# The last two batches of a vision block: order of the attention waves, buffers of the 8-bit rows, and the last row maximum

## The chip, the cores and the metric

The kernel runs on one core of one Trainium2 chip. The metric is the device time of one execution in microseconds (us). The engines are TensorE (PE, matmul), VectorE (DVE), ScalarE (ACT), GpSimd (POOL) and SyncE (SP), whose queue issues every transfer here.

## The reference

For 16 batches of 128 tokens with 1024 channels the block computes three stages; the first (a state-space kernel evaluated as `h`, by exponentials and a contraction) and the layout of its rows are over long before the part that is changed.

```python
h = tok(x, ...)                                     # [16, 128, 1024]
n = layernorm(h)
q, k, v = n @ wq.T, n @ wk.T, n @ wv.T              # 32 heads of 32; rotary on q and k
p = softmax(where(causal, q k^T / sqrt(32), -1e30))
h = h + (p v) @ wo.T
n = layernorm(h)
amax = max(abs(n), axis=1)                          # one per row
iscale = amax / 127
q8 = clip(round(n / max(iscale, 1e-12)), -127, 127) # int8
h = h + (q8 @ qweight_t) * iscale * wscale + bias   # int32 product
```

## The kernel before

The tokens of a batch are the 128 partitions, so each stage of a batch is a few instructions over 512 or 1024 columns. f32 operands of the attention's products are split into two f16 halves, high and low (ScalarE copies the high half, GpSimd subtracts for the low one), and a product is three matmuls instead of one: a projection of 512 output columns takes 8 x 3 = 24 matmuls of 128x512, and the feed-forward product, in bf16 on 8-bit values, 8 for 512 columns.

Batches run in a software pipeline, and the order on each engine is written out by hand: the blocks `sync`, `gpsimd`, `vector`, `scalar` and `tensor` each list their calls, and semaphores tie them together. An engine works strictly in its own order. The loop `for i in range(1, LAST)` covers batches 1 to 14; behind it each engine has a written-out ending for batch 15 (`LAST`) and for what is left of 14 and 13. The change is in these endings.

Per batch `b` the names are these. The 32 heads go in 8 *waves* of four. `scores(b, hf)` makes the scores of four waves on TensorE; `maxima(b, w)` (VectorE, L1289 to L1293) masks them and finds the row maxima; `probabilities(b, w)` (ScalarE) takes the exponentials and their high half, `probabilities_low` (GpSimd, L1146) the low half, `probabilities_turned` (SP, L1005) transposes both by DMA into one of three buffers; `weigh(b, w)` (TensorE, L1607 to L1609) multiplies with the values, and `normalise(b, w)` (VectorE, L1301 and L1303) divides. `weigh` of a wave waits for `normalise` of two waves before. Four normalised waves make one half of the outputs: `outputs_high`, `outputs_low`, `outputs_turned` (SP, L1013), and then `projected(b, hf, ks)` (TensorE, L282) multiplies with the output weights; `ks` = first or second names the half of the *inputs* that it uses and `hf` the half of its columns, so that four calls of 12 matmuls make one batch. `residual` (VectorE, L1233 and L214) adds the result to the stream and collects mean and variance (L218), `inverse_root` (GpSimd, L243 and L246) makes the scale of the normalisation, `residual_normed` (L222) applies it, `row_largest` (L1250) finds the row's largest magnitude, `quantise` (L1254 to L1264) makes the 8-bit row, `quantised_turned` (SP, L1020; for the last batch in two halves, L1026) transposes it into `q8t`, `ffn(b, hf)` (TensorE, L1618) multiplies, `ffn_out` (VectorE, L1314 and L1319) scales and adds, `add_bias` (GpSimd, L1141) adds the bias, and `store` writes the batch out.

In the ending before, TensorE does for batch 15: waves 0 to 6, the first quarter of the output projection, wave 7, the feed-forward product of batch 13, the other three quarters of the projection, the feed-forward product of batch 14, and at last that of batch 15. All feed-forward products read one buffer `q8t`; the bank of batch 14's product is another than that of the others (`ffn_bank`).

## Time and profile before

| | |
|---|---|
| median of 3 runs | 965.25 us (964.23 to 966.33) |
| profiled execution: its time | 966.14 us |
| profiled execution: its span | 964.2 us |
| TensorE busy | 881.8 us, 91% |
| VectorE busy | 728.3 us, 76% |
| ScalarE busy | 491.7 us, 51% |
| GpSimd busy | 483.1 us, 50% |
| mean granted TensorE clock | 0.977 |

The span is the profiled execution from its first to its last instruction; its time is 1.94 us longer than that. The shares are means over the whole span. In the page's slices TensorE is 90% busy or more nearly throughout, and in the last three of the 40 slices (24.1 us each) its digits are 8, 6 and 4, while the granted clock reads 7 and 8 tenths in the last two. The stretch that the change touches is from about 897 us to the end at 964.2 us. Times in the rows below are microseconds from the start of the span.

### The profile page before, as it was taken

Reading aid. Unit: us, or ns where it says so; the run is one execution under the profiler, and the core shown is the slowest. Engines: PE = TensorE matmul, PEld = TensorE weight load, DVE = VectorE, ACT = ScalarE, POOL = GpSimd, SP = SyncE. Lnnn points to the kernel's source line nnn. Section 1 sums busy time; section 2 is a strip of 40 time slices with the busy share of each in tenths; the row PEclk is TensorE's granted clock in tenths of the full one; section 3 lists DMA queues with packets and bytes.
Section 4 is the critical chain, followed back from the end, with each engine's and each line's share of the span. In section 5 each row is a group of like instructions: output and inputs, shape, how many; then the busy total and the mean of one; then the engine's idle time right before and its main releaser. Section 6 shows DMA issues by size and latency. Waiting matters only on the chain.

```text
span 964.2 us, 18994 instructions
## 1 busy us (share of the span) xinstructions
PE 881.8 (91%) x6976; PEld 452.7 (47%) x6976; DVE 728.3 (76%) x1398; ACT 491.7 (51%) x1053; POOL 483.1 (50%) x531
## 2 busy tenths in 40 slices
PE   1557999999999998999999999999999999999864
PEld 0254565565544443444445444544454445444431
DVE  7999879976531676778777787787777876878775
ACT  6874547565422575545445455454554554555520
POOL 3173326566634354546465455564554646545641
PEclk9888999999999999999999999999999999999978
DMA  8944784666775979988888878878899889887952
GB/s 331 401 134 118 201 219 131 191 190 189 214 192 153 212 156 202 174 160 149 160 161 154 160 134 170 166 152 154 154 155 167 140 166 164 148 167 136 164 111 65
DMA packets 370939, 165.50 MB, mean 172 GB/s; under 512 B 324640, under 2 KB 353056, under 8 KB 370848
## 3 DMA queue, kind: packets, MB, share of 16 engines
q1 hardware_dynamic: 370848, 164.30, 78.4%
q8 instruction: 55, 0.90, 0.4%
q14 instruction: 36, 0.29, 0.1%
HBM read 50.87 MB, written 33.69 MB: 88 GB/s over the span
## 4 chain that ended last, share of the span: by engine, by line
PE 50%; DVE 10%; DMA 3%; ACT 3%; POOL 3%; issue 2%; SPq 1%; ACTq 0%; DVEq 0%
PE pj L282 39%; PE pj L1618 4%; DVE negmax L1291 2%; PE sc L1597 2%; DVE sc L1289 2%; DMA xt<-x_dram 1%; ACT pr L1475 1%; PE ops L282 1%; PE ops L1607 1%; POOL wt L1146 1%; PE ops L1609 1%; PE ops L1608 1%; DMA xs<-x_dram 1%; SPq L1005 1%; DVE wt L1328 1%
## 5 line engine op out<-in xcount | busy, mean ns | idle before, releaser
L282 PE MATMUL pj<-wt,xt 128*128 128x512 f16 x1440 | 323.6, 381 | 13.6 <-DMA xt<-xs 8.3
L1146 POOL TENSOR_TENSOR wt<-pr,wt 128x512 f16<-128x512 f32 x128 | 153.0, 1196 | 205.4 <-ACT wt L1479 205.4
L1475 ACT ACTIVATE pr<-sc,negmax 128x128 f32<-128x128 f32 x512 | 145.8, 368 | 211.7 <-DVE negmax L1293 211.6
L282 PEld LDWEIGHTS pj<-wt,xt 128*128 128x128 f16 x1440 | 137.8, 98 | 174.6 <-issue 10.5
L282 PE MATMUL pj<-wt,ot 128*128 128x512 f16 x768 | 176.6, 384 | 3.0 <-DVE wt L1328 2.9
L282 PE MATMUL pj<-wt,xs 128*128 128x512 f16 x768 | 173.0, 379 | 1.8 <-DMA xs<-x_dram 1.8
L1146 POOL TENSOR_TENSOR qs<-qr,qs 128x512 f16<-128x512 f32 x64 | 87.0, 1360 | 73.8 <-ACT qs L1468 69.2
L282 PEld LDWEIGHTS pj<-wt,ot 128*128 128x128 f16 x768 | 73.4, 99 | 88.9 <-issue 4.6
L282 PEld LDWEIGHTS pj<-wt,xs 128*128 128x128 f16 x768 | 72.3, 97 | 84.3 <-issue 2.0
L1291 DVE TENSOR_REDUCE negmax<-sc 128x4 f32<-128x512 f32 x128 | 88.5, 691 | 4.4
L1289 DVE TENSOR_TENSOR sc<-sc,cst 128x512 f32<-128x512 f32 x128 | 88.0, 687 | 4.6 <-PE sc L1597 4.1
L1269 DVE SCALAR_TENSOR_TENSOR qr<-pj,coef,sinp 128x256 f32<-128x256 f32 x64 | 30.7, 480 | 77.8 <-ACT sinp L1456 39.9
L1479 ACT ACTIVATE wt<-pr 128x512 f16<-128x512 f32 x128 | 80.6, 630 | 5.9 <-DMA wt<-wt 1.9
L243 POOL TENSOR_TENSOR st<-st,cst 128x1 f32<-128x1 f32 x128 | 37.5, 293 | 72.7 <-DVE st L218 65.0
L497 POOL TENSOR_TENSOR wt<-wt 128x1024 f16<-128x1024 f32 x24 | 54.3, 2271 | 33.3 <-ACT wt L754 33.3
L1618 PE MATMUL pj<-wf,q8t 128*128 128x512 bf16 x240 | 58.4, 389 | 6.3 <-DMA q8t<-wt 6.3
L1607 PE MATMUL ops<-vh,wt 128*128 128x33 f16 x512 | 52.3, 179 | 12.9 <-DVE o L1303 9.1
L847 PE MATMUL ps_k<-wf,fa 128*128 128x128 f32 x256 | 52.2, 287 | 9.2 <-DVE wt L531 9.2
L262 POOL TENSOR_TENSOR xs<-kl,xs 128x1024 f16<-128x1024 f32 x14 | 41.4, 2958 | 31.9 <-ACT xs L257 31.9
L1607 PEld LDWEIGHTS ops<-vh,wt 128*128 128x128 f16 x512 | 43.2, 96 | 27.3 <-DMA wt<-wt 7.6
L1609 PE MATMUL ops<-vh,wt 128*128 128x33 f16 x512 | 51.6, 178 | 0.0
L1608 PE MATMUL ops<-vl,wt 128*128 128x32 f16 x512 | 51.6, 177 | 0.0
(176 smaller groups left out, 1323.6 us busy)
## 6 DMA issues: line engine op xcount, KB each, us to landing
kl<-k_dram SPq DMA_DIRECT2D x22, 512.0 KB, 4.4
k_dram<-kst SPq DMA_DIRECT2D x32, 256.0 KB, 3.0
x_dram<-xs SPq DMA_DIRECT2D x14, 512.0 KB, 3.0
vh_dram<-vh SPq DMA_DIRECT2D x16, 264.0 KB, 2.7
vh<-vh_dram SPq DMA_DIRECT2D x32, 132.0 KB, 2.7
wt<-in_L_attn_wv SPq DMA_DIRECT2D x8, 512.0 KB, 7.3
wt<-in_L_attn_wk SPq DMA_DIRECT2D x8, 512.0 KB, 15.1
wt<-in_L_attn_wq SPq DMA_DIRECT2D x8, 512.0 KB, 9.0
```

The source lines that it names most:

```text
L282: last = pe.matmul(bank, a(k), wt[:, m, k, hf, part], start=(k, n) == (0, 0), stop=(k, n) == (NA - 1, 2))
L497: pool.tensor_tensor(dst[:, :, 1], staged(j).rearrange("p (f n) -> p f n", f=2), dst[:, :, 0], ALU.subtract).then_inc(tile_low, 1)
L847: last = pe.matmul(o, f[:, q % 2, h].rearrange("p c a -> p (c a)"), mags[:, q % 2, h].rearrange("p s t -> p (s t)"), start=f is fa, stop=f ...
L1146: pool.tensor_tensor(out_, full, high, ALU.subtract).then_inc(done, 1)
L1289: dve.tensor_tensor(s4, s4, mask.unsqueeze(1).to_broadcast([P, 4, P]), ALU.add).then_inc(masked, 1)
L1291: dve.tensor_reduce(negmax[:, w], s4, AX_X, ALU.max, negate=True).then_inc(max_found, 1)
L1475: last = act.activation(pr[:, g % 2, j], sc[:, w % 4, j], ACT.Exp, bias=negmax[:, w, j:j + 1])
L1479: act.activation(psp[:, g % 3, 0], pr[:, g % 2].rearrange("p j t -> p (j t)"), ACT.Copy).then_inc(ph_rdy, 1)
L1607: pe.matmul(oview[:, g % 2, at:at + HD + 1], pt[:, g % 3, 0, j], vh[:, h], start=True, stop=False)
L1608: pe.matmul(oview[:, g % 2, at:at + HD], pt[:, g % 3, 0, j], vl[:, h], start=False, stop=False)
L1609: last = pe.matmul(oview[:, g % 2, at:at + HD + 1], pt[:, g % 3, 1, j], vh[:, h], start=False, stop=True)
L1618: last = pe.matmul(ffn_bank(b, hf), q8t[:, k], wf[:, k, hf * HALF:(hf + 1) * HALF], start=k == 0, stop=k == NA - 1)
```

## The change

Nothing of what is computed changes. These are the edits:

- **TensorE, start of the ending:** `scores(15, 1)` stands between the two first-half calls of batch 14's projection instead of behind both.
- **VectorE:** `normalise(14, 5)` moves ahead of the rotation of the last keys. `maxima(15, 7)` is done ahead of `normalise(15, 2)`; both halves of `residual(14)` and `normalise` of waves 4 and 5 come ahead of `quantise(13)`, which stood before them.
- **Waves 3 to 7 of batch 15** stand in a row on ScalarE, GpSimd and SP, with the first half of the outputs behind wave 7 (before: behind wave 5). On TensorE the first quarter of the projection and batch 13's feed-forward product no longer stand around wave 7; all 48 matmuls of the projection follow in one piece, then the products of 13 and 14.
- **`keep_clock(bank, n)`** is new: `n` matmuls of 128x512 on old data whose results nobody reads. Six stand before and six behind `weigh(15, 6)`, eight and ten between batch 14's feed-forward product and batch 15's, the ten behind a wait for the first half of the last 8-bit row.
- **Buffers:** the turned 8-bit rows of batches 14 and 15 get places of their own in the key weights' memory, so `last_quantised_turned` no longer waits for batch 14's product, and batch 13's scale is kept in a column of its own, as is its product.
- **The last row maximum:** for batch 15 the largest magnitude is no longer searched in the normalised row, but from the smallest and largest value of the row before its normalisation (two `tensor_reduce` over 1024 columns, L1444 and L1445 of the new kernel), which are normalised like the row (2 columns) and reduced to one.
- **The outputs:** `ffn_out` of batches 13 and 14 (four halves) all stand behind the quantisation of batch 15 on VectorE; `store(13)` stands behind the last transposes on SP.

```diff
@@ -869,10 +870,14 @@
         rden = sb("rden", [P, 2, 4])
         coef = sb("coef", [P, 5])
         quant = sb("quant", [P, 3])
-        last_scale_of_ffn = sb("last_scale_of_ffn", [P, 1])[:]
+        extremes, extremes_rdy = sb("extremes", [P, 2]), sem("extremes_rdy")
+        last_scales_of_ffn = sb("last_scales_of_ffn", [P, 2])
         pt = wt[:, V, 1:4].rearrange("p b f r n -> p b (f r n)")[:, :, 0:2 * 4 * P].rearrange("p b (r j t) -> p b r j t", r=2, t=P)
         psp = wt[:, V, 4:7].rearrange("p b f r n -> p b (f r n)")[:, :, 0:2 * 4 * P].rearrange("p b (r n) -> p b r n", r=2)
         last_ot = wt[:, V, 7].rearrange("p f r n -> p (f r n)").rearrange("p (f r k t) -> p f r k t", f=2, r=2, t=P)
+        last_products = qs[:].rearrange("p a r n -> p (a r n)").bitcast(F32)
+        last_q8t = {LAST_Q8 + n: wt[:, K, n].rearrange("p f r n -> p (f r n)").bitcast(BF16)[:, 0:L].rearrange("p (k t) -> p k t", t=P)
+                    for n in range(2)}
         last_rows_out = wt[:, Q, 0].rearrange("p f r n -> p (f r n)").bitcast(F32)
         q8 = wt[:, V, 0, 0].rearrange("p r n -> p (r n)").bitcast(BF16)
         sc = ctx.enter_context(nc.psum_tensor("sc", [P, 4, 4, P], F32))
@@ -907,6 +912,10 @@
         FFN_ORDER = [(0, 1)] * NB
         FFN_ORDER[LAST - 1] = (1, 0)
+        def turned_q8(b):
+
+            return last_q8t[b] if b >= LAST_Q8 else q8t[:]
+
         def stream(b):
             return last_rows_out if b == LAST else (hb, kl)[b % 2]
@@ -1016,14 +1025,16 @@
             def quantised_turned(b):
                 sp.wait_ge(q8_rdy, b + 1)
-                need(sp, f_full, 2 * b)
-                sp.dma_start_transpose(q8t[:], q8).then_inc(q8_turned, 16)
+                if b < LAST_Q8:
+                    need(sp, f_full, 2 * b)
+                else:
+                    sp.wait_ge(k_full3, 2 * NB)
+                sp.dma_start_transpose(turned_q8(b), q8).then_inc(q8_turned, 16)
             def last_quantised_turned(hf):
                 sp.wait_ge(last_q8[hf], 1)
-                sp.wait_ge(f_full, 2 * LAST)
-                sp.dma_start_transpose(q8t[:, 4 * hf:4 * hf + 4], hs_(q8, hf)).then_inc(last_q8_turned[hf], 16)
+                sp.dma_start_transpose(turned_q8(LAST)[:, 4 * hf:4 * hf + 4], hs_(q8, hf)).then_inc(last_q8_turned[hf], 16)
             def last_stored(hf):
@@ -1114,17 +1125,15 @@
             probabilities_turned(LAST, 3)
             load_values(LAST, 1)
             load_residual(LAST)
-            for w in range(4, 6):
+            for w in range(4, WAVES):
                 probabilities_turned(LAST, w)
             outputs_turned(LAST, 0)
-            for w in range(6, WAVES):
-                probabilities_turned(LAST, w)
             quantised_turned(LAST - 2)
             outputs_turned(LAST, 1)
-            store(LAST - 2)
             quantised_turned(LAST - 1)
             for hf in range(2):
                 last_quantised_turned(hf)
+            store(LAST - 2)
             store(LAST - 1)
             for hf in range(2):
                 last_stored(hf)
...
@@ -1306,8 +1313,8 @@
             def ffn_out(b, hf):
                 place, n = FFN_ORDER[b].index(hf), 2 * b + FFN_ORDER[b].index(hf) + 1
-                product_ = qr[:, hf] if b == LAST - 1 else hs_(tmp, hf)
-                factor = last_scale_of_ffn if b == LAST - 1 else quant[:, 1:2]
+                product_ = {LAST - 2: hs_(last_products, hf), LAST - 1: qr[:, hf]}.get(b, hs_(tmp, hf))
+                factor = last_scales_of_ffn[:, b - LAST + 2:b - LAST + 3] if b in (LAST - 2, LAST - 1) else quant[:, 1:2]
                 if b == 0 and hf == 0:
                     dve.wait_ge(rows_in, 32)
                 dve.wait_ge(f_full, n)
@@ -1402,9 +1409,10 @@
             residual(LAST - 2, 1)
             for w in range(2):
                 maxima(LAST, w)
+            normalise(LAST - 1, 5)
             keys_rotated(LAST, 1)
             maxima(LAST, 2)
-            for w in range(5, WAVES):
+            for w in range(6, WAVES):
                 normalise(LAST - 1, w)
             maxima(LAST, 3)
             residual_normed(LAST - 2)
@@ -1412,32 +1420,40 @@
             normalise(LAST, 0)
             maxima(LAST, 4)
             normalise(LAST, 1)
-            for w in range(5, 7):
+            for w in range(5, WAVES):
                 maxima(LAST, w)
             for w in range(2, 4):
                 normalise(LAST, w)
-            maxima(LAST, 7)
+            for hf in range(2):
+                residual(LAST - 1, hf)
+            for w in range(4, 6):
+                normalise(LAST, w)
             quantise(LAST - 2)
-            residual(LAST - 1, 0)
-            normalise(LAST, 4)
-            residual(LAST - 1, 1)
-            for w in range(5, WAVES):
+            dve.tensor_copy(last_scales_of_ffn[:, 0:1], quant[:, 1:2]).then_inc(ffn_scale_rdy, 1)
+            for w in range(6, WAVES):
                 normalise(LAST, w)
-            for hf in range(2):
-                ffn_out(LAST - 2, hf)
-            dve.wait_ge(out_rdy, LAST - 1)
+            dve.wait_ge(ffn_scale_rdy, 1)
             residual_normed(LAST - 1)
             row_largest(LAST - 1)
             quantise(LAST - 1)
-            dve.tensor_copy(last_scale_of_ffn, quant[:, 1:2]).then_inc(ffn_scale_rdy, 1)
+            dve.tensor_copy(last_scales_of_ffn[:, 1:2], quant[:, 1:2]).then_inc(ffn_scale_rdy, 1)
             for hf in range(2):
                 residual(LAST, hf)
-            dve.wait_ge(ffn_scale_rdy, 1)
-            ffn_out(LAST - 1, 1)
+            dve.wait_ge(ffn_scale_rdy, 2)
+            dve.wait_ge(k_turned, 16 * 2 * NB)
+            dve.tensor_reduce(extremes[:, 0:1], stream(LAST)[:], AX_X, ALU.max).then_inc(extremes_rdy, 1)
+            dve.tensor_reduce(extremes[:, 1:2], stream(LAST)[:], AX_X, ALU.min).then_inc(extremes_rdy, 1)
+            dve.wait_ge(extremes_rdy, 2)
+            normed(dve, LAST, 1, extremes[:], extremes[:]).then_inc(extremes_rdy, 1)
             residual_normed(LAST)
-            row_largest(LAST)
+            dve.wait_ge(extremes_rdy, 3)
+            linked(dve.tensor_reduce(quant[:, 0:1], extremes[:], AX_X, ALU.max, apply_absolute_value=True), 5 * LAST + 1)
+            dve.wait_ge(x2_rdy, NB)
             quantise(LAST)
-            ffn_out(LAST - 1, 0)
+            for hf in range(2):
+                ffn_out(LAST - 2, hf)
+            for hf in FFN_ORDER[LAST - 1]:
+                ffn_out(LAST - 1, hf)
             for hf in range(2):
                 ffn_out(LAST, hf)
...
@@ -1615,9 +1629,14 @@
                 if b == 0:
                     pe.wait_ge(w8_rdy, NA)
                 for k in ks:
-                    last = pe.matmul(ffn_bank(b, hf), q8t[:, k], wf[:, k, hf * HALF:(hf + 1) * HALF], start=k == 0, stop=k == NA - 1)
+                    last = pe.matmul(ffn_bank(b, hf), turned_q8(b)[:, k], wf[:, k, hf * HALF:(hf + 1) * HALF], start=k == 0, stop=k == NA - 1)
                 if NA - 1 in ks:
                     last.then_inc(f_full, 1)
+
+            def keep_clock(bank, n):
+
+                for _ in range(n):
+                    pe.matmul(bank, wt[:, K, 2, 0, 0, 0:P], wt[:, K, 2, 0, 0], start=True, stop=True)
             oview = ops[:].rearrange("p b k t -> p b (k t)")
@@ -1711,28 +1730,35 @@
             for w in range(5, WAVES):
                 weigh(LAST - 1, w)
             pe.wait_ge(k_rot, 2 * NB)
-            for hf in range(2):
-                projected(LAST - 1, hf, first)
+            projected(LAST - 1, 0, first)
             scores(LAST, 1)
+            projected(LAST - 1, 1, first)
             for w in range(2):
                 weigh(LAST, w)
             projected(LAST - 1, 0, second)
             weigh(LAST, 2)
             projected(LAST - 1, 1, second)
-            for w in range(3, 7):
+            pe.wait_ge(p_rdy, WAVES * LAST + 6)
+            for w in range(3, 6):
                 weigh(LAST, w)
-            pe.wait_ge(p_rdy, WAVES * LAST + 6)
-            projected(LAST, 0, first)
+            keep_clock(score_bank(0), 6)
+            weigh(LAST, 6)
+            keep_clock(score_bank(0), 6)
             weigh(LAST, 7)
-            for hf in range(2):
-                pe.wait_ge(op_taken, 2 * (LAST - 1) + hf + 1)
-                ffn(LAST - 2, hf)
-            projected(LAST, 1, first)
-            for hf in range(2):
-                projected(LAST, hf, second)
-            pe.wait_ge(p_rdy, WAVES * NB)
-            for hf in FFN_ORDER[LAST - 1]:
-                ffn(LAST - 1, hf)
+            for part in (first, second):
+                for hf in range(2):
+                    projected(LAST, hf, part)
+            for b in (LAST - 2, LAST - 1):
+                for hf in FFN_ORDER[b]:
+                    if b == LAST - 2:
+                        pe.wait_ge(op_taken, 2 * (LAST - 1) + hf + 1)
+                    else:
+                        pe.wait_ge(p_rdy, WAVES * NB)
+                    ffn(b, hf)
+            pe.wait_ge(o_normed, WAVES * NB)
+            keep_clock(oview[:, 0], 8)
+            pe.wait_ge(last_q8[0], 1)
+            keep_clock(oview[:, 0], 10)
             for part in range(2):
                 pe.wait_ge(last_q8_turned[part], 16)
                 for hf in range(2):
```

VectorE from the maxima of wave 7 on, before:

```order
L1289 TENSOR_TENSOR sc<-sc,cst 128x512
L1291 TENSOR_REDUCE negmax<-sc 128x4
L1293 TENSOR_SCALAR negmax<-negmax 128x4
L1254 TENSOR_SCALAR quant<-quant 128x1
L1255 TENSOR_SCALAR quant<-quant 128x1
L1256 RECIPROCAL quant<-quant 128x1
L1263 TENSOR_SCALAR tmp<-tmp,quant 128x1024
L1264 TENSOR_SCALAR wt<-tmp 128x1024
L1233 SCALAR_TENSOR_TENSOR hb<-pj,coef,hb 128x512
L214 BN_STATS st<-hb 128x6
L1301 RECIPROCAL rden<-ops 128x4
L1303 TENSOR_TENSOR o<-ops,rden 128x4x32
```

and now, behind the two `normalise` (waves 2 and 3) that follow the maxima:

```order
L1240 SCALAR_TENSOR_TENSOR hb<-pj,coef,hb 128x512
L215 BN_STATS st<-hb 128x6
L1240 SCALAR_TENSOR_TENSOR hb<-pj,coef,hb 128x512
L215 BN_STATS st<-hb 128x6
L219 BN_AGGR st<-st 128x2
L1308 RECIPROCAL rden<-ops 128x4
L1310 TENSOR_TENSOR o<-ops,rden 128x4x32
L1308 RECIPROCAL rden<-ops 128x4
L1310 TENSOR_TENSOR o<-ops,rden 128x4x32
L1261 TENSOR_SCALAR quant<-quant 128x1
L1262 TENSOR_SCALAR quant<-quant 128x1
L1263 RECIPROCAL quant<-quant 128x1
```

The three small rows and the two of 1024 columns (`quantise(13)`) stood ahead of both `residual` halves and of wave 4's division; now they stand behind both and behind waves 4 and 5. At the end of TensorE's order, from the last rows of wave 7 on (`ops<-vh,wt` is the weighing, `sc<-wt` the output projection, `<-wf,` a feed-forward product), before:

```order
L1607 MATMUL ops<-vh,wt 128x33
L1608 MATMUL ops<-vl,wt 128x32
L1609 MATMUL ops<-vh,wt 128x33
L1618 MATMUL pj<-wf,q8t 128x512 x16
L282 MATMUL sc<-wt 128x512 x36
L1618 MATMUL sc<-wf,q8t 128x512 x16
L1618 MATMUL pj<-wf,q8t 128x512 x16
```

and now:

```order
L1621 MATMUL ops<-vh,wt 128x33
L1622 MATMUL ops<-vl,wt 128x32
L1623 MATMUL ops<-vh,wt 128x33
L283 MATMUL sc<-wt 128x512 x48
L1632 MATMUL pj<-wf,q8t 128x512 x16
L1632 MATMUL sc<-wf,wt 128x512 x16
L1639 MATMUL ops<-wt 128x512 x18
L1632 MATMUL pj<-wf,wt 128x512 x16
```

The three quarters of the projection (x36) have become the whole of it (x48) and stand directly behind wave 7; batch 13's product (`pj`) stands behind them, and 18 matmuls that nobody reads stand ahead of the last product. VectorE from the last mean and variance on, before:

```order
L218 BN_AGGR st<-st 128x2
L1314 SCALAR_TENSOR_TENSOR qr<-sc,last_scale_of_ffn,wsc 128x512
L1319 TENSOR_TENSOR hb<-hb,qr 128x512
L222 TENSOR_SCALAR tmp<-wt,st 128x1024
L1250 TENSOR_REDUCE quant<-tmp 128x1
L1254 TENSOR_SCALAR quant<-quant 128x1
L1255 TENSOR_SCALAR quant<-quant 128x1
L1256 RECIPROCAL quant<-quant 128x1
L1260 TENSOR_SCALAR tmp<-tmp,quant 128x512
L1261 TENSOR_SCALAR wt<-tmp 128x512
L1260 TENSOR_SCALAR tmp<-tmp,quant 128x512
L1261 TENSOR_SCALAR wt<-tmp 128x512
```

and now:

```order
L219 BN_AGGR st<-st 128x2
L1444 TENSOR_REDUCE extremes<-wt 128x1
L1445 TENSOR_REDUCE extremes<-wt 128x1
L223 TENSOR_SCALAR extremes<-extremes,st 128x2
L223 TENSOR_SCALAR tmp<-wt,st 128x1024
L1450 TENSOR_REDUCE quant<-extremes 128x1
L1261 TENSOR_SCALAR quant<-quant 128x1
L1262 TENSOR_SCALAR quant<-quant 128x1
L1263 RECIPROCAL quant<-quant 128x1
L1267 TENSOR_SCALAR tmp<-tmp,quant 128x512
L1268 TENSOR_SCALAR wt<-tmp 128x512
```

The reduction of the normalised row (`L1250`, 1024 columns) has become two reductions ahead of the normalisation and one over two columns behind it, and one half of batch 14's output (`L1314`, `L1319`) is gone from between.

## Rows read from the trace of the kernel before

**Rows 1.** Timeline, TensorE: start us, us, engine, line, operation, count [idle before <-releaser].
```profile
902.26 0.18 PE L1607 MATMUL ops<-vh,wt 128*128 128x33 f16 x1 [3.84 <-DVE o L1303]
...
909.53 0.85 PE L1597 MATMUL sc<-kt,qt 32*128 32x128 f16 x48
910.31 0.19 PE L1607 MATMUL ops<-vh,wt 128*128 128x33 f16 x1
...
920.08 0.19 PE L1607 MATMUL ops<-vh,wt 128*128 128x33 f16 x1 [2.98 <-DMA wt<-wt]
...
921.38 0.21 PE L1607 MATMUL ops<-vh,wt 128*128 128x33 f16 x1 [0.84 <-DMA wt<-wt]
...
925.41 0.19 PE L1607 MATMUL ops<-vh,wt 128*128 128x33 f16 x1 [3.51 <-DVE o L1303]
...
925.74 5.28 PE L282 MATMUL sc<-wt 128*128 128x512 f16 x12
...
934.62 7.93 PE L282 MATMUL sc<-wt 128*128 128x512 f16 x36
```

**Rows 2.** Windows: us, busy us (instructions) by engine, TensorE's granted clock, DMA share, GB/s.
```profile
902.20:909.60 7.40, 7.34 (x42) 3.09 (x46) 5.25 (x9) 3.59 (x10) 6.57 (x6) 0.77 0.91 132
917.00:925.40 8.40, 1.08 (x28) 0.80 (x25) 7.96 (x15) 3.95 (x11) 4.38 (x4) 0.72 1.00 153
925.40:930.80 5.40, 5.39 (x24) 2.06 (x25) 2.15 (x7) 0.00 (x0) 1.69 (x7) 0.50 0.31 59
```

**Rows 3.** Timeline, VectorE, same columns as group 1.
```profile
899.29 0.48 DVE L1269 SCALAR_TENSOR_TENSOR qr<-pj,coef,sinp 128x256 f32<-128x256 f32 x1 [0.92 <-ACT sinp L1456]
...
911.29 0.69 DVE L1289 TENSOR_TENSOR sc<-sc,cst 128x512 f32<-128x512 f32 x1
...
913.24 0.69 DVE L1289 TENSOR_TENSOR sc<-sc,cst 128x512 f32<-128x512 f32 x1
...
920.04 1.74 DVE L1263 TENSOR_SCALAR tmp<-tmp,quant 128x1024 f32<-128x1024 f32 x1
...
931.36 0.18 DVE L1301 RECIPROCAL rden<-ops 128x4 f32<-128x4 f32 x1 [3.67 <-PE ops L1609]
...
944.11 0.21 DVE L218 BATCH_NORM_AGGREGATE st<-st 128x2 f32<-128x12 f32 x1
...
947.44 0.81 DVE L222 TENSOR_SCALAR tmp<-wt,st 128x1024 f32<-128x1024 f32 x1
948.28 1.22 DVE L1250 TENSOR_REDUCE quant<-tmp 128x1 f32<-128x1024 f32 x1
...
950.11 0.84 DVE L1260 TENSOR_SCALAR tmp<-tmp,quant 128x512 f32<-128x512 f32 x1
...
958.82 0.75 DVE L1314 SCALAR_TENSOR_TENSOR tmp<-pj,quant,wsc 128x512 f32<-128x512 f32 x1 [5.17 <-PE pj L1618]
...
961.00 0.69 DVE L1319 TENSOR_TENSOR wt<-wt,tmp 128x512 f32<-128x512 f32 x1
```

**Rows 4.** Chain that ended last, 930 to 965 us: start us, us, what.
```profile
951.44 2.44 DMA q8t<-wt
...
953.93 4.87 PE pj L1618 x12
```

**Rows 5.** Timeline, GpSimd, same columns as group 1.
```profile
946.37 0.19 POOL L246 TENSOR_TENSOR st<-st 128x1 f32<-128x1 f32 x1
948.33 2.34 POOL L1141 TENSOR_TENSOR wt<-wt,bia 128x1024 f32<-128x1024 f32 x1 [1.77 <-DVE tmp L222]
```

**Rows 6.** Tile kt (turned keys), 890 to 965 us: its transpose and its landing.
```profile
L997 SPq DMA_TRANSPOSE kt<-qs x1: 1232/1232/1232, 902.7 to 902.7; - x1
...
DMA to landing us min/median/max: 3.2/3.2/3.2
```

**Rows 7.** Tile osp (attention outputs before turning), 915 to 965 us, the same.
```profile
L1013 SPq DMA_TRANSPOSE wt<-osp x2: 1232/1236/1241, 919.6 to 933.8; - x2
...
DMA to landing us min/median/max: 3.0/3.9/4.8
```


## What it will do to the time: the prediction

> **What bounds the kernel now.** I read the chain of waits for the last 60 us first, then the timelines of TensorE and VectorE side by side, then TensorE's clock by stretch, and at last the landings of the transposes. The change touches only the ending, so a gain can only come from there. The reader is to see an alternation: no engine is busy throughout, each waits for another.
>
> Three stretches show it. Wave 6 of batch 15 is weighed at 925.4 after 3.51 us of idle TensorE, released by VectorE [rows 1], which had batch 13's quantisation and half of batch 14's residual ahead of the division that TensorE needed. Around it TensorE had little to do (busy 1.08 of 8.4 us) and its granted clock fell to half: the mean of 917.0 to 925.4 is 0.72, that of 925.4 to 930.8 is 0.50 [rows 2]. So the first 12 projection matmuls took 5.28 us, 0.44 each, and the 36 later ones 7.93 us, 0.22 each [rows 1]. These are the two levels, 1.2 and 2.4 GHz. The last mean and variance are ready at 944.11 + 0.21 = 944.3 [rows 3]; I call this moment S. From S the chain is serial: the normalised row from 947.44, its maximum (1.22), three small operations, the 8-bit row, a transpose of 2.44 us at 951.44, 12 matmuls in 4.87 us at half clock at 953.93, and the outputs from 958.82 [rows 3, 4]. The last output operation ends at 961.00 + 0.69 = 961.7, S + 17.4 [rows 3], and the span 2.5 us later.
>
> The sum has two terms: how much earlier S comes, and how much shorter the way from S to the end is.
>
> **Term 1, the start.** Moving batch 14's division of wave 5 costs nothing: it takes some 0.4 us in the 0.92 us in which VectorE waited for ScalarE before the rotation [rows 3]. It frees TensorE, which stood 3.84 us until 902.26 for it [rows 1]. Now the first 12 projection matmuls can run once the rotation is done, about 900.2 to 902.8. The scores need the turned keys, issued at 902.7 and landing 3.2 us later, 905.9 [rows 6], where before they began at 909.53 [rows 1]. But this frees no maxima: on VectorE they stand behind the division of wave 0, and wave 0 is now weighed behind the scores (0.85) and 12 more matmuls. At full clock that is 905.9 + 0.85 + 2.6 = 909.4, at half clock 912.1; before it was 910.31 [rows 1]. Which? Before, the idle time of 3.84 us was followed by a mean clock of 0.77 over 7.4 us [rows 2], that is 0.23 x 7.4 / 0.5 = 3.4 us at half, a loss of 1.7. The new gap, 902.8 to 905.9, is nearly as long, so I take the same 1.7: wave 0 at 911.0, which is 0.7 later than before (bounds 0.9 earlier to 1.8 later).
>
> **Term 1, waves 4 to 7.** Before, wave 4 went from its mask at 911.29 to the weighing at 920.08, wave 5 from 913.24 to 921.38 [rows 1, 3]. These steps are unchanged, so they come at 920.8 and 922.1. On VectorE one maximum with a division takes 1.95 (913.24 - 911.29). Four maxima with three divisions are 3 x 1.95 + 1.5 = 7.4 from 912.0, so to 919.4; the two residual halves 2 x (0.75 + 0.7) + 0.2 = 3.1, to 922.5; waves 4 and 5 0.4 each, to 923.3. Wave 6 then no longer waits for VectorE. What is late next is TensorE's own filling work: 6 matmuls from 922.6 are 1.3 us at full or 2.6 us at half clock. After a stretch as empty as before I take half: 925.2, wave 6 to 925.7, six more 1.3 to 2.6, wave 7 at 927.0 to 928.3. Its probabilities need a buffer that wave 4's transpose frees at 920.8. Copy, difference and transpose are a part of the 8.8 us of wave 4 less 1.5 for its maximum, so they land by 928.1 at the latest. I take wave 7 at 927.5. Batch 13's quantisation, now behind wave 5, ends by 926 or 927: 1.74 us for a 1024-column multiplication beside GpSimd, 0.81 for one alone [rows 3], twice, and small operations. It doesn't delay wave 7's division at 928.
>
> **Term 1, the projection.** Before, 2.4 us passed from that division (931.36) to the issue of its transpose (933.8) [rows 3, 7]. The landing takes 3.0 to 4.8 [rows 7]; with nothing beside it I take 3.0: 928.0 + 2.4 + 3.0 = 933.4. The first 24 matmuls fill 928 to 933.3, since the filling matmuls and these make more than the 5.28 us of unbroken work after which the clock rose before [rows 1, 2]. The other 24 take to 933.4 + 5.3 = 938.7. From the end of the last projection (942.55) to S was 1.8 us, so S = 940.5, against 944.3: 3.8 us earlier. It is what the product of batch 13 (16 x 0.22 = 3.5) and the cold burst (12 x 0.22 = 2.6) no longer put ahead of it, less the later start. Bounds: 939.3 (wave 0 and both fillings warm) to 943.5 (wave 0 at 912.1, landing 4.8).
>
> **Term 2, from S to the end.** Two reductions of 1.22 [rows 3] end at S + 2.5. The root, which ended at S + 2.3 before (946.37 + 0.19 [rows 5]), is hidden by them. Two columns 0.2, the row 0.8: S + 3.5 (before 947.44 + 0.81 = S + 3.9, since half of an output of batch 14 stood ahead). The maximum over two columns replaces 1.22 by some 0.16, and three small operations 0.6: S + 4.2. One would now count a half multiplication of 0.5 and a subtraction of 0.45, 8-bit row at S + 5.2. But the rows say otherwise: GpSimd's bias, released by the normalised row, ran 948.33 to 950.67 [rows 5], and the half multiplication that began at 950.11 ended at 950.95, 0.28 after it, having taken 0.84 us [rows 3]. Now the bias runs S + 3.5 to S + 5.9, and VectorE arrives at S + 4.2, so I end the multiplication at S + 6.2 and the first 8-bit half at S + 6.6 (before S + 7.1). Bounds: S + 5.2 to S + 6.8.
>
> The Trainium skill (SBUF — State Buffer, section "Who interferes with whom") says just this of `tensor_scalar` beside GpSimd: "Whoever issues first gets the shared pair for the whole instruction; the other fully blocks (not throttle)". The trace agrees (0.84 us, ended with GpSimd's). By the rule most of what the new maximum saves is waited away; without it term 2 would be 1.0 larger.
>
> The transpose (2.44 [rows 4]) lands at S + 9.0. TensorE meanwhile does 16 + 16 + 8 + 10 = 50 matmuls of 0.22 from S - 1.8, 11 us, to S + 9.2: the filling is just covered and not free, and it decides if any of it is cold. Being busy since 928, TensorE runs the last 12 in 2.65 instead of 4.87: S + 11.9. Yet VectorE is later. After the second 8-bit half (S + 7.4) it has four output halves of batches 13 and 14 at (961.69 - 958.82) / 2 = 1.43 each [rows 3], 5.7 us, to S + 13.1. There the outputs of batch 15 begin, where before it was S + 14.5. So this term is 1.4. The warm clock is worth no more than the part up to VectorE's queue. I take off 0.1 because the stores of batches 13 and 14 (512 KB each) are now issued behind the last transposes, the second beside the last ones: 1.3. The added waits hold nobody: the one on SP for the keys' product is over since 900, TensorE's for wave 5's exponentials stands ahead of a weighing that needs them transposed anyway, and behind its wait for the last 8-bit row stand only filling and the product of that row. Bounds 0.5 (a cold filling) to 2.6 (nothing blocked).
>
> **Sum.** 3.8 + 1.3 = 5.1 us from the profiled execution's 966.14: 961.0. That execution is 0.9 above the median of its runs, so against 965.25 I expect 960.3.
>
> **The rivals.**
>
> *Warm all through.* The gap at 903 is shorter than the old one; if the clock does not fall there, wave 0 comes at 909.4 and everything 1.6 earlier, and if the bias does not block VectorE 1.0 more is saved. For it: the new gap is 0.7 us shorter than the 3.84 of before. Against it: the mean clock of 0.77 behind that one [rows 2] and the 0.84 us [rows 3]. Time 957 to 958.
>
> *The gain stays in the waits.* Wave 0 at 912.1, both fillings at half clock, the output transpose landing after 4.8 us: S at 943.5, and with the ten matmuls behind the last 8-bit row cold, term 2 at 0.5. Gain 1.3: 964.
>
> *Slower: the clock stays low.* The place is the 48 projection matmuls. If twelve filling matmuls between waits don't raise the clock, the projection costs 0.44 instead of 0.22 each. From 23 cold ones (5.1 / 0.22) the gain is gone; at all 48 with their followers on TensorE the end comes at 971. For it: small bursts in 917.0 to 925.4 left the clock at half. Against it: 5.28 us of unbroken cold work were enough before, so it costs 2.6 us, not 10.6.
>
> *The edit does nothing,* because another wait is the last: excluded for wave 6, which VectorE alone held; for the maximum of extremes it is nearly what I expect (0.5 of 1.2 us).
>
> **The numbers.** Forecast case 0.60 (958 to 962.5); warm 0.17; gain in the waits 0.15; slower 0.08. What a measurement can tell from no change is 0.2%, 1.9 us: faster is below 963.3, slower above 967.2. The forecast and the warm case are faster, the third case is split half and half: faster 0.85, within 0.2% 0.08, slower 0.07. The range 957.2 to 963.6 leaves out the slower case, the top of the third and the tip of the warm one, about 2 in 10.
>
> **What would show it.** Right: in the new profile wave 6 follows its filling matmuls with no wait for VectorE; wave 0 near 911; the 48 matmuls in one piece ending near 939 at clock 1.00; the half multiplication of the last row over 1 us long and ending with GpSimd's bias; the last outputs start when VectorE's queue, not TensorE, lets them. Wrong: a granted clock of 0.5 beyond 931, TensorE idle ahead of wave 7 for VectorE, or the last product waiting for filling matmuls by more than half a microsecond.

## The result, and the profile after

The changed kernel takes 958.64 us in the median of five runs (956.51 to 963.32), the kernel before 965.67 in five beside them; the ratio is 0.9942 with a 95% interval of 0.9924 to 0.9959. The forecast was 960.3 with a range of 957.2 to 963.6. A second set of six runs of the same kernel gave 0.9923 (0.9902 to 0.9945).

The profiled execution of the changed kernel happens to be the longest of its five: 963.32 us, span 961.5. Its gain over the profiled execution of before is 2.8 us, not 7. The profile's page shows no reason for this, the timeline does: the first mask of batch 15, ahead of which nothing was changed, stands at 897.8 us, against 895.2 before. From here on I therefore count from that mask, M, and call what lies behind it the *ending*. The ending takes 961.5 - 897.8 = 63.7 us, against 964.2 - 895.2 = 69.0 before: 5.3 us shorter.

First TensorE's timeline after (start us, us, engine, line, operation, count, idle before and what ended it); it answers to [rows 1].

```profile
908.90 1.21 PE L1611 MATMUL sc<-kt,qt 32*128 32x128 f16 x48 [2.21 <-ACT pr L1491]
910.05 4.03 PE L283 MATMUL pj<-wt,ot 128*128 128x512 f16 x12
...
925.03 2.72 PE L1639 MATMUL sc<-wt 128*128 128x512 f16 x6
...
927.93 2.32 PE L1639 MATMUL sc<-wt 128*128 128x512 f16 x6
930.09 0.18 PE L1621 MATMUL ops<-vh,wt 128*128 128x33 f16 x1
...
930.40 5.34 PE L283 MATMUL sc<-wt 128*128 128x512 f16 x24
936.13 5.35 PE L283 MATMUL sc<-wt 128*128 128x512 f16 x24 [0.39 <-DMA wt<-osp]
...
948.23 4.05 PE L1639 MATMUL ops<-wt 128*128 128x512 f16 x18
952.28 3.63 PE L1632 MATMUL pj<-wf,wt 128*128 128x512 bf16 x16
```

The scores of waves 4 to 7 start at 908.90, M + 11.1 (before M + 14.3), after a wait for ScalarE's exponentials, and the 12 matmuls behind them take 4.03 us, partly at half clock. Around wave 6, weighed between them, the two groups of filling matmuls (`L1639`) took 2.72 and 2.32 us; wave 7 is weighed at 930.09. The 48 projection matmuls run in two pieces with 0.39 us between them, in which the second half of the outputs had not landed, and from 930.40 on the engine is hardly idle, the 18 filling matmuls at 948.23 (4.05 us) included, up to the last product, which now takes 3.63 us instead of 5.72.

The windows of the same kernel (busy us and instructions of each engine, then the granted clock, DMA share and GB/s), which answer to [rows 2]:

```profile
908.90:914.20 5.30, 5.30 (x72) 2.72 (x73) 1.54 (x2) 0.52 (x1) 3.46 (x2) 0.68 0.93 114
922.90:929.60 6.70, 5.30 (x47) 2.42 (x46) 5.39 (x17) 1.28 (x3) 5.11 (x10) 0.50 1.02 161
930.40:956.00 25.60, 25.11 (x120) 10.90 (x116) 21.18 (x35) 0.63 (x1) 7.53 (x10) 1.00 0.23 54
```

The clock is at 1.2 GHz from wave 4's weighing through the first filling and most of the second (0.50 up to 929.60), and at 2.4 GHz from the projection on (1.00), where before it was at half for the first 12 projection matmuls and for most of the last product [rows 2, 4].

VectorE after, which answers to [rows 3]:

```profile
906.51 1.07 DVE L1300 TENSOR_SCALAR negmax<-negmax 128x4 f32<-128x4 f32 x1
...
914.46 0.18 DVE L1308 RECIPROCAL rden<-ops 128x4 f32<-128x4 f32 x1 [3.99 <-PE ops L1623]
...
926.67 0.75 DVE L1270 TENSOR_SCALAR tmp<-tmp,quant 128x1024 f32<-128x1024 f32 x1
...
930.59 0.18 DVE L1308 RECIPROCAL rden<-ops 128x4 f32<-128x4 f32 x1 [1.95 <-PE ops L1623]
...
943.03 0.21 DVE L219 BATCH_NORM_AGGREGATE st<-st 128x2 f32<-128x12 f32 x1
943.16 1.19 DVE L1444 TENSOR_REDUCE extremes<-wt 128x1 f32<-128x1024 f32 x1
944.26 1.21 DVE L1445 TENSOR_REDUCE extremes<-wt 128x1 f32<-128x1024 f32 x1
...
945.80 0.81 DVE L223 TENSOR_SCALAR tmp<-wt,st 128x1024 f32<-128x1024 f32 x1
...
947.29 2.03 DVE L1267 TENSOR_SCALAR tmp<-tmp,quant 128x512 f32<-128x512 f32 x1
...
956.10 0.74 DVE L1321 SCALAR_TENSOR_TENSOR tmp<-pj,quant,wsc 128x512 f32<-128x512 f32 x1
...
958.27 0.69 DVE L1326 TENSOR_TENSOR wt<-wt,tmp 128x512 f32<-128x512 f32 x1
```

and GpSimd after, which answers to [rows 5]:

```profile
905.29 2.27 POOL L1155 TENSOR_TENSOR wt<-pr,wt 128x512 f16<-128x512 f32 x2
...
945.31 0.20 POOL L247 TENSOR_TENSOR st<-st 128x1 f32<-128x1 f32 x1
946.69 2.35 POOL L1150 TENSOR_TENSOR wt<-wt,bia 128x1024 f32<-128x1024 f32 x1 [1.19 <-DVE tmp L223]
```

VectorE stands still for 3.99 us until wave 0 is weighed (914.46) and for 1.95 us for wave 7 (930.59). The last mean and variance, S, are there at 943.03 + 0.21 = 943.24. The root ends at 945.51 and the second of the two reductions at 945.47. The bias runs 946.69 to 949.04, and the scaling of the first half row, issued at 947.29, takes 2.03 us and ends 0.28 behind the bias. Batch 15's outputs start at 956.10 = S + 12.9 and end at 958.96 = S + 15.7.

### The profile page after: what moved, and what is told of

Its sections match the earlier page's. It is cut to its first block, busy times and chain, and to the rows that moved or that the text cites. A ratio compares the mean times of both kernels' runs of the same rounds, so it can differ in the third digit from the quotient of the medians.

```text
span 961.5 us, 19059 instructions
## 1 busy us (share of the span) xinstructions
PE 888.7 (92%) x7006; PEld 456.9 (48%) x7006; DVE 730.2 (76%) x1402; ACT 492.0 (51%) x1053; POOL 485.2 (50%) x531
## 4 chain that ended last, share of the span: by engine, by line
PE 43%; DVE 13%; DMA 4%; POOL 4%; ACT 4%; issue 2%; SPq 2%; ACTq 0%; DVEq 0%
PE pj L283 34%; PE pj L1632 3%; DVE negmax L1298 2%; DVE sc L1296 2%; DMA xs<-x_dram 2%; ACT pr L1491 2%; DMA xt<-x_dram 1%; PE sc L1611 1%; POOL wt L1155 1%; PE ops L283 1%; PE ops L1621 1%; SPq L1014 1%; DVE hb L1326 1%; PE ops L1623 1%; ACT wt L1495 1%
## 5 line engine op out<-in xcount | busy, mean ns | idle before, releaser
L244 POOL TENSOR_TENSOR st<-st,cst 128x1 f32<-128x1 f32 x128 | 38.2, 298 | 71.6 <-DVE st L219 64.0
L1632 PE MATMUL pj<-wf,q8t 128*128 128x512 bf16 x224 | 52.7, 379 | 0.0
L848 PE MATMUL ps_k<-wf,wt 128*128 128x128 f32 x256 | 52.3, 288 | 0.0
## 6 DMA issues: line engine op xcount, KB each, us to landing
wt<-in_L_attn_wk SPq DMA_DIRECT2D x8, 512.0 KB, 15.1
```

The lines of the kernel that those rows point to most:

```text
L848: last = pe.matmul(o, f[:, q % 2, h].rearrange("p c a -> p (c a)"), mags[:, q % 2, h].rearrange("p s t -> p (s t)"), start=f is fa, stop=f ...
L1632: last = pe.matmul(ffn_bank(b, hf), turned_q8(b)[:, k], wf[:, k, hf * HALF:(hf + 1) * HALF], start=k == 0, stop=k == NA - 1)
```

## The experiments

The kernels from no filling to quantise first are the changed kernel with one thing altered; bias last has three edits, and less filling is bias last with a fourth. For each, one execution was traced. The table has the median and the ratio of all runs of it to runs of the kernel before on the same chip, and from the traced execution the times of M (from the start of the span), of wave 0 and wave 7 being weighed and of S (all three from M), and of batch 15's outputs and the end (both from S). The ending is S plus the end. The four kernels from no filling to early mask ran on one chip (where the kernel before took 965.50 in eleven runs); the row "changed, again" and the three from front undone to quantise first on another (963.70 in seventeen); the row "before, again" and the last two on a third (964.45 in eleven). So the ratios compare better than the medians. Each has five or six runs, product 13 first twelve.

| kernel | median us | ratio (95%) | M | wave 0 | wave 7 | S | outputs | end | ending |
|---|---|---|---|---|---|---|---|---|---|
| before | 965.25 | | 895.2 | 15.1 | 35.6 | 49.1 | 14.5 | 19.9 | 69.0 |
| before, again | 963.71 (one run) | | 892.8 | 15.7 | 35.9 | 49.3 | 14.5 | 19.8 | 69.2 |
| changed | 958.64 | 0.9942 (0.9924 to 0.9959) | 897.8 | 16.1 | 32.3 | 45.4 | 12.9 | 18.3 | 63.7 |
| changed, again | 957.02 | 0.9923 (0.9902 to 0.9945) | 890.6 | 14.5 | 31.0 | 44.1 | 12.9 | 18.2 | 62.4 |
| no filling | 958.99 | 0.9930 (0.9914 to 0.9945) | 894.8 | 14.5 | 29.1 | 44.5 | 13.4 | 18.7 | 63.2 |
| old maximum | 956.95 | 0.9917 (0.9903 to 0.9931) | 891.5 | 15.8 | 31.1 | 44.2 | 12.7 | 18.1 | 62.2 |
| late bias | 957.63 | 0.9927 (0.9910 to 0.9945) | 893.2 | 15.6 | 33.1 | 46.2 | 12.9 | 18.3 | 64.5 |
| early mask | 956.35 | 0.9905 (0.9889 to 0.9920) | 892.1 | 14.9 | 29.7 | 42.9 | 12.9 | 18.3 | 61.1 |
| front undone | 958.09 | 0.9937 (0.9913 to 0.9961) | 895.8 | 16.0 | 31.3 | 44.5 | 12.9 | 18.2 | 62.7 |
| product 13 first | 961.77 | 0.9974 (0.9960 to 0.9989) | 893.0 | 14.7 | 32.0 | 48.9 | 13.1 | 18.4 | 67.2 |
| quantise first | 957.97 | 0.9937 (0.9913 to 0.9960) | 894.6 | 15.9 | 33.4 | 46.6 | 12.9 | 18.2 | 64.8 |
| bias last | 954.63 | 0.9894 (0.9871 to 0.9918) | 895.2 | 14.5 | 28.7 | 42.0 | 10.8 | 16.2 | 58.2 |
| less filling | 956.70 | 0.9918 (0.9897 to 0.9938) | 895.5 | 14.7 | 29.1 | 45.1 | 10.8 | 16.1 | 61.2 |

### Is the ending what changed, and by how much?

The changed kernel was run again unaltered:

> The changed kernel, unaltered, so that its part from the first mask of batch 15 to the end is read from a second execution beside the variants. In the profiled executions so far the part ahead of that mask, which the change does not touch, took 891.5 to 897.8 us. Theory (that scatter is the clock of the unchanged part, and the ending is worth 5 to 6.5 us): the ending again takes 62 to 64 us against 69.0 before, whatever the start shows. Rival (the ending itself scatters as much as the whole): an ending outside 61.5 to 65.

and the kernel before as well, in one more execution:

> The kernel before, unaltered, for a second reading of its ending. Theory: from the first mask of batch 15 to the end 68 to 71 us (69.0 in the first reading), against 62.3 and 63.7 in the changed kernel's two, while the part ahead of it scatters. Rival: the 69.0 was an unusual one, and the ending is 66 to 67.

M came at 890.6 and 892.8, the endings at 62.4 and 69.2 us. So the part ahead of M scatters by 7.3 us over the thirteen traces (890.6 to 897.8) in code that is the same in all, and the ending gained 5.3 and 6.8 us (69.0 - 63.7, 69.2 - 62.4), 6.1 in the mean. Both endings lie where the theories put them, and the rivals fail. That the scatter ahead of M is the clock's is not shown: the means of the granted clock over the span, 0.980 with M at 890.6 and 0.981 with M at 895.8 (front undone), do not go with it. In the two executions of the changed kernel the start of the scatter can be read: the mean and variance that stand at 276.3 and 275.5 us are followed by those of the next stage at 387.6 and 383.7. What sets them apart there stays open.

The ending scatters too, and more than these two traces show. The kernels called old maximum and late bias differ from the changed kernel only behind S, so four traces in the table share all their code up to S: there S is at M + 44.1 to 46.2, and wave 7 is weighed 15.2 to 17.4 us behind wave 0. A single trace of a variant says something about S only where it leaves this range. One stretch is much steadier: from wave 7's weighing to S all four take 13.1 us (13.5 in both traces of before).

### The projection and batch 13's product

```diff
-            for part in (first, second):
-                for hf in range(2):
-                    projected(LAST, hf, part)
-            for b in (LAST - 2, LAST - 1):
...
+            for hf in range(2):
+                pe.wait_ge(op_taken, 2 * (LAST - 1) + hf + 1)
+                ffn(LAST - 2, hf)
+            for part in (first, second):
+                for hf in range(2):
+                    projected(LAST, hf, part)
```

> The changed kernel with batch 13's feed-forward product between wave 7 and the output projection, so that the projection waits for it. Theory (taking this product of 3.45 us out from ahead of the projection is the largest single term): S comes 3.5 to 4.7 us later, nothing is gained behind S because VectorE's queue decides there, and the kernel is 3.5 to 4.5 us slower than the changed one, about 962.5. Rival (the projection's second half waits for the output transpose and hides it): less than 1.5 us slower.

TensorE's timeline of this kernel:

```profile
926.09 3.61 PE L1632 MATMUL pj<-wf,q8t 128*128 128x512 bf16 x16 [0.72 <-DMA q8t<-wt]
929.54 10.52 PE L283 MATMUL sc<-wt 128*128 128x512 f16 x48
```

The product (3.61 us) waited 0.72 us for its 8-bit row and pushed the 48 matmuls behind it. S comes at M + 48.9, 3.5 and 4.8 us later than in the two traces of the changed kernel and 2.7 beyond the range above. From wave 7 to S it is 16.9 us instead of the steady 13.1, 3.8 more, and the median, 961.77, is 3.1 and 4.8 us above those of the changed kernel (4.8 on the same chip). Of the 6.1 us this is the largest single part: a product that nothing waits for was standing ahead of the chain that sets the end. From S on nothing is given back (18.4 against 18.3): the last product starts later here, at S + 10.3, but VectorE's queue hides that, and the outputs come 0.2 us later (13.1 against 12.9).

### The filling

```diff
-            keep_clock(score_bank(0), 6)
             weigh(LAST, 6)
-            keep_clock(score_bank(0), 6)
...
-            pe.wait_ge(o_normed, WAVES * NB)
-            keep_clock(oview[:, 0], 8)
-            pe.wait_ge(last_q8[0], 1)
-            keep_clock(oview[:, 0], 10)
```

> The changed kernel without any of its 30 filling matmuls (none around wave 6, none ahead of the last product). Theory (filling pays where it stands ahead of the 48 projection matmuls): waves 6 and 7 are weighed up to 1 us earlier, but the 48 matmuls begin at half clock for 3 to 5 us, 1.5 to 2.5 us lost; at the end the last product begins at S + 9.0 partly cold and ends 0 to 2.2 us later, of which VectorE's queue hides 1.0. Together 1 to 3 us slower than the changed kernel, so 959.6 to 961.6 in the median. Rival (filling only delays wave 7, and VectorE hides the rest): within 0.5 us of the changed kernel or faster.

```profile
922.57 0.21 PE L1621 MATMUL ops<-vh,wt 128*128 128x33 f16 x1 [2.02 <-DMA wt<-wt]
...
923.86 0.21 PE L1621 MATMUL ops<-vh,wt 128*128 128x33 f16 x1 [0.77 <-DMA wt<-wt]
...
925.18 12.33 PE L283 MATMUL sc<-wt 128*128 128x512 f16 x48 [0.80 <-DMA wt<-osp]
...
948.30 5.31 PE L1632 MATMUL pj<-wf,wt 128*128 128x512 bf16 x16 [3.89 <-DMA wt<-wt]
```

Here the rival came nearer: 958.99 us, within 0.4 us of the changed kernel's first median, ratios 0.9930 against 0.9942 and 0.9923. Without the filling, wave 7 is weighed 14.6 us behind wave 0 instead of 16.2 and 16.5. The projection then takes 12.33 us instead of 11.1 with its gap (930.40 to 941.48), since its first part is at half clock: 48 at 0.22 would be 10.5, so 1.8 us are lost. From wave 0 to S the kernel without filling needs 30.0 us, the changed one 29.3 and 29.7: the filling around wave 6 costs almost what it brings. The four traces with the changed kernel's code up to S give 28.4 to 30.6 for this stretch, so one trace can't tell the two apart.

What the filling does on either side is clearer. From wave 7 to S the kernel without it takes 15.4 us instead of the 13.1 of all four. Of these 2.3 us, 1.3 are the projection itself (12.33 instead of 11.1) and 1.0 is that it starts 1.3 us behind wave 7 instead of 0.3, since the turned first half of the outputs has not landed (0.80 us idle, released by `osp`). Against that, wave 7 comes 14.6 us behind wave 0, below the 15.2 to 17.4 with filling. At the end the last product takes 5.31 us instead of 3.63, and the outputs start at S + 13.4 instead of 12.9: of 1.7 us there 0.5 show. That the end group helps by this half a microsecond is seen in the trace alone; the medians can't tell it.

### GpSimd's bias and the new maximum

```diff
-            dve.tensor_reduce(extremes[:, 0:1], stream(LAST)[:], AX_X, ALU.max).then_inc(extremes_rdy, 1)
-            dve.tensor_reduce(extremes[:, 1:2], stream(LAST)[:], AX_X, ALU.min).then_inc(extremes_rdy, 1)
...
             residual_normed(LAST)
+            row_largest(LAST)
```

> The changed kernel with the last row's maximum searched in the normalised row again (one reduction over 1024 columns behind the normalisation), all else as changed. Theory (GpSimd's bias holds up the scaling of the 8-bit row): the normalised row comes at S + 3.1 instead of S + 3.4, the bias ends at S + 5.5, the reduction and the small operations at S + 5.0, and the half scaling ends 0.3 behind the bias, at S + 5.8, earlier than in the changed kernel (S + 6.1). So the same time or 0.3 us faster than the changed kernel. Rival (the reductions count with their length): the 8-bit row comes 1 us later and the kernel is 0.5 to 1 us slower than the changed one.

VectorE of this kernel, and GpSimd beside it:

```profile
938.03 0.81 DVE L223 TENSOR_SCALAR tmp<-wt,st 128x1024 f32<-128x1024 f32 x1 [2.40 <-POOL st L247]
938.88 1.22 DVE L1257 TENSOR_REDUCE quant<-tmp 128x1 f32<-128x1024 f32 x1
...
940.71 0.85 DVE L1267 TENSOR_SCALAR tmp<-tmp,quant 128x512 f32<-128x512 f32 x1
```

```profile
938.92 2.34 POOL L1150 TENSOR_TENSOR wt<-wt,bia 128x1024 f32<-128x1024 f32 x1 [1.03 <-DVE tmp L223]
```

With the old maximum the scaling is issued 1.0 us later relative to S (S + 5.1 instead of 4.1), but it takes 0.85 us instead of 2.03 and ends 0.3 us behind the bias again (941.56 against 941.26). It is over at S + 5.9 instead of S + 6.1. The outputs begin at S + 12.7 instead of 12.9, and the median, 956.95, is no higher than the changed kernel's. The theory holds: beside this bias the maximum from the extremes gains nothing, since the time that it saves is spent waiting for GpSimd.

```diff
             inverse_root(pool, LAST, 1)
+            pool.wait_ge(last_q8[1], 1)
             add_bias(LAST)
```

> The changed kernel, but GpSimd adds the last bias only once both halves of the last 8-bit row are written. Theory: the first half scaling takes 0.5 instead of 2.03 us, the 8-bit halves come at S + 5.0 and S + 5.9, 1.5 us earlier; then TensorE's 18 filling matmuls end last, at S + 9.0, and VectorE's additions of batches 13 and 14 (two operands in SBUF) run beside the bias. If the bias does not hold these up, batch 15's outputs start at S + 11.9 instead of S + 12.9: 1 us faster than the changed kernel. If it holds them up as it did the scaling, each for as long as it runs: the same time as the changed kernel or up to 1 us slower. Rival (no hold-up by GpSimd at all, the 2.03 us has another cause): the half scaling stays at 2 us.

```profile
943.48 0.49 DVE L1268 TENSOR_SCALAR tmp<-tmp,quant 128x512 f32<-128x512 f32 x1
...
945.20 0.74 DVE L1322 SCALAR_TENSOR_TENSOR qs<-pj,last_scales_of_ffn,wsc 128x512 f32<-128x512 f32 x1
945.98 2.28 DVE L1327 TENSOR_TENSOR kl<-kl,qs 128x512 f32<-128x512 f32 x1
948.18 0.74 DVE L1322 SCALAR_TENSOR_TENSOR qs<-pj,last_scales_of_ffn,wsc 128x512 f32<-128x512 f32 x1
```

```profile
945.36 2.35 POOL L1150 TENSOR_TENSOR wt<-wt,bia 128x1024 f32<-128x1024 f32 x1 [3.68 <-DVE wt L1269]
```

The scaling takes 0.49 us. The hold-up has moved: the addition of two SBUF operands issued at 945.98 takes 2.28 us instead of 0.69 and ends only behind the bias (948.26, the bias at 947.71), while the scaling with one operand in PSUM at 945.20, during which the bias began, took its ordinary 0.74. The outputs stay at S + 12.9. This is the "same time" branch of the expectation. The ratio, 0.9927, is between the two of the changed kernel. That this trace has a late S (46.2) belongs to the waves ahead of it, which this edit does not touch.

### VectorE's order around waves 0 to 7

```diff
-            normalise(LAST, 0)
             maxima(LAST, 4)
+            normalise(LAST, 0)
             normalise(LAST, 1)
```

> The changed kernel with the maxima of wave 4 ahead of the division of wave 0 on VectorE. Theory (the earlier scores of waves 4 to 7 were not used because VectorE stood at wave 0's division, 3.99 us idle): wave 4's mask starts right behind the scores, 4 us earlier, and waves 5 to 7 1.5 us earlier; S comes 1 to 1.5 us earlier and the time is 1 to 1.5 us shorter than the changed kernel's. Rival (filling, projection and transposes set the pace of waves 6 and 7): no more than 0.3 us.

```profile
904.75 0.70 DVE L1296 TENSOR_TENSOR sc<-sc,cst 128x512 f32<-128x512 f32 x1
...
907.41 0.18 DVE L1308 RECIPROCAL rden<-ops 128x4 f32<-128x4 f32 x1 [0.18 <-PE ops L1623]
...
908.25 0.69 DVE L1296 TENSOR_TENSOR sc<-sc,cst 128x512 f32<-128x512 f32 x1
```

Wave 4's mask comes at M + 12.7 instead of 17.1 and 15.4, the masks of waves 6 and 7 0.7 to 2.4 us earlier, and S at M + 42.9, 2.5 and 1.3 us earlier. The ratio is 0.9905, the lowest of the single edits, against 0.9942 and 0.9923. Its S lies 1.2 us below the lowest of the four traces of the changed kernel's code, and a second trace with the same code up to S (bias last, below) has 42.0. The theory holds: the earlier scores were there, and VectorE's order had left them unused. In the total time the gain is less sure, since the interval of the ratio (0.9889 to 0.9920) overlaps that of the changed kernel's second set.

```diff
-            normalise(LAST - 1, 5)
             keys_rotated(LAST, 1)
             maxima(LAST, 2)
-            for w in range(6, WAVES):
+            for w in range(5, WAVES):
...
-            projected(LAST - 1, 0, first)
+            for hf in range(2):
+                projected(LAST - 1, hf, first)
             scores(LAST, 1)
-            projected(LAST - 1, 1, first)
```

> The changed kernel with the front of the ending as before: the scores of waves 4 to 7 behind both first-half projections of batch 14, and the division of batch 14's wave 5 behind the key rotation. Theory (the earlier scores gained nothing, since VectorE waits for wave 0's weighing): wave 0 is weighed 15.1 us behind the first mask as before, where the changed kernel showed 16.1, and the time is that of the changed kernel or up to 1 us less. Rival (the front edits are part of the gain): 1 us or more slower.

```profile
903.21 7.91 PE L283 MATMUL pj<-wt,ot 128*128 128x512 f16 x24
```

Wave 0 is weighed at M + 16.0, the median is 958.09 and the ending 62.7 us. Wave 0 and the ending lie between the two of the changed kernel, the ratio (0.9937) between its 0.9923 and 0.9942. So no gain of the two front edits by themselves shows. The value expected for wave 0 (15.1) missed, because the 24 matmuls took 7.91 us here instead of 7.03: how many of them fall to half clock differs from execution to execution, and the same is seen in the changed kernel's two traces (wave 0 at M + 16.1 and 14.5).

```diff
-            for hf in range(2):
-                residual(LAST - 1, hf)
-            for w in range(4, 6):
-                normalise(LAST, w)
             quantise(LAST - 2)
             dve.tensor_copy(last_scales_of_ffn[:, 0:1], quant[:, 1:2]).then_inc(ffn_scale_rdy, 1)
+            residual(LAST - 1, 0)
+            normalise(LAST, 4)
+            residual(LAST - 1, 1)
+            normalise(LAST, 5)
```

> The changed kernel with batch 13's quantisation ahead of both residual halves and of waves 4 and 5's divisions on VectorE, as before. Theory (VectorE's order only mattered while wave 6 waited for nothing else; now the filling and wave 7's transpose set wave 7): wave 6 0.5 to 1 us later, wave 7 and the time 0 to 1 us later. Rival (this order is what brought the gain): 2 to 3.5 us slower.

The median is 957.97, 0.7 us below the changed kernel's first and 0.9 above its second; in the trace wave 7 is 17.5 us behind wave 0, against 16.2 and 16.5. Wave 6 is 15.2 us behind wave 0, against 13.6 and 13.7: 1.5 later, where the theory said 0.5 to 1. Wave 7 is thus 1.0 to 1.3 us late, a little over the theory (0 to 1) and short of the rival (2 to 3.5). But 17.4 and S at 46.2 stand in the late bias kernel too, which has this order unaltered (here 17.5 and 46.6), so neither trace nor median separates this edit from none. What the trace does show is that TensorE did not wait for VectorE ahead of wave 6: VectorE had divided wave 4 by 923.91, while the first filling matmuls ran until 925.9. Why the old order cost more in the old kernel, where the projection's first quarter and not filling stood behind wave 6, is argued and was not run.

### The early mask, a later bias and less filling together

The edits, shortened (waits and signals are left out):

```diff
-            normalise(LAST, 0)
             maxima(LAST, 4)
+            normalise(LAST, 0)
...
             inverse_root(pool, LAST, 1)
+            pool.wait_ge(last_q8[1], 1)
             add_bias(LAST)
...
-                ffn_out(LAST - 2, hf)
+            for b, hf in waiting:                    # the four halves of batches 13 and 14: all scalings ...
+                dve.scalar_tensor_tensor(out=product_, in0=ffn_bank(b, hf), ...)
+            for b, hf in waiting:                    # ... then all additions
+                dve.tensor_tensor(hs_(stream(b), hf), hs_(stream(b), hf), product_, ALU.add)
...
-            keep_clock(oview[:, 0], 10)
+            keep_clock(oview[:, 0], 3)
```

> The changed kernel with three edits: wave 4's maxima ahead of wave 0's division; GpSimd's last bias only after both last 8-bit halves, with VectorE's four scalings of batches 13 and 14 (one operand in PSUM) ahead of their four additions (two operands in SBUF), so that the bias runs beside the scalings; 3 instead of 10 filling matmuls behind the last 8-bit row. Theory (GpSimd holds up VectorE's copying and two-operand forms and not the scalings): S as in the run with wave 4's maxima first, the last product starts at S + 7.6, batch 15's outputs at S + 11.2 instead of S + 12.9, the end at S + 16.6: 1.6 us less than that run, ratio to the kernel before about 0.989. Rival (the scalings are held up too): outputs at S + 13, no gain over that run.

VectorE, GpSimd and TensorE of this kernel:

```profile
941.25 0.49 DVE L1268 TENSOR_SCALAR tmp<-tmp,quant 128x512 f32<-128x512 f32 x1
...
942.98 1.40 DVE L1459 SCALAR_TENSOR_TENSOR qs<-pj,last_scales_of_ffn,wsc 128x512 f32<-128x512 f32 x2
944.30 1.40 DVE L1459 SCALAR_TENSOR_TENSOR qr<-sc,last_scales_of_ffn,wsc 128x512 f32<-128x512 f32 x2
945.61 1.28 DVE L1466 TENSOR_TENSOR kl<-kl,qs 128x512 f32<-128x512 f32 x2
...
948.02 0.74 DVE L1322 SCALAR_TENSOR_TENSOR tmp<-pj,quant,wsc 128x512 f32<-128x512 f32 x1
```

```profile
943.14 2.36 POOL L1150 TENSOR_TENSOR wt<-wt,bia 128x1024 f32<-128x1024 f32 x1 [3.68 <-DVE wt L1269]
```

```profile
942.18 2.54 PE L1651 MATMUL ops<-wt 128*128 128x512 f16 x11
944.71 3.63 PE L1644 MATMUL pj<-wf,wt 128*128 128x512 bf16 x16
```

The bias (943.14 to 945.50) lies beside the four scalings, which keep their length (1.40 us for each two, in steps of 0.7), and the additions behind it too. The last product starts at S + 7.5 and the outputs at S + 10.8 instead of 12.9; the end is at S + 16.2. With the early mask the ending is 58.2 us, 10.8 less than before, and the median 954.63, ratio 0.9894 (0.9871 to 0.9918). The theory holds in the trace, and the outputs came 0.4 us earlier than it said. The 1.6 us over the kernel with the early mask alone can't be read from the total times (0.9894 against 0.9905, with intervals that overlap). By an estimate, up to 0.9 of the 2.1 us at the outputs needs the shorter filling: with all 18 matmuls (4.05 us) from S + 5.0 the last product would start at S + 9.0, and its first 12 matmuls at 0.22 us would end at S + 11.7. The last maximum, too, may be worth something here: the scaling is no longer held up (issued at S + 4.1, 0.49 us), so the 1.0 us by which the extremes bring it forward may count. No kernel with the old maximum and the late bias was run.

```diff
-            keep_clock(score_bank(0), 6)
+            keep_clock(score_bank(0), 4)
             weigh(LAST, 6)
-            keep_clock(score_bank(0), 6)
+            keep_clock(score_bank(0), 2)
```

> The run before this one with 4 and 2 instead of 6 and 6 filling matmuls around wave 6. Theory (filling costs on wave 7 about what it gives the projection): within 0.7 us of that run. Rival (any filling is worth its time only if it is enough to raise the clock before the projection): 1 to 2 us slower, with the projection's first matmuls at half clock.

```profile
920.71 1.87 PE L1651 MATMUL sc<-wt 128*128 128x512 f16 x4
...
923.87 1.02 PE L1651 MATMUL sc<-wt 128*128 128x512 f16 x2
...
926.21 12.62 PE L283 MATMUL sc<-wt 128*128 128x512 f16 x48 [0.98 <-DMA wt<-osp]
```

Against that run: 956.70 us, 2.1 slower in the median, with intervals that overlap (0.9897 to 0.9938 against 0.9871 to 0.9918). In the trace all six fillings and the start of the projection are at half clock and the 48 matmuls take 12.62 us instead of 10.53. The rival's mechanism is what the trace shows: S is at M + 45.1, against 42.9 and 42.0 in the two traces with this early mask and six and six, and wave 7 to S takes 15.9 us against 13.1 and 13.3. But the groups of six ran at full clock throughout in that other trace (1.46 us for six), so that a part of the difference can be when the clock fell and rose in these two executions and not the count of matmuls. Whether six and six pay stays open: against none at all, in the changed kernel, no gain shows; against four and two, with the early mask, S is 2.2 and 3.1 us earlier in the traces, and the medians lean the same way without settling it.

## Why the prediction was right, point by point

**S.** Predicted 3.8 us earlier; the traces say 49.1 and 49.3 before against 45.4 and 44.1 after: 3.7 for the profiled pair, 4.5 between the means. That the profiled pair meets the 3.8 so closely is in part luck, since S scatters from 44.1 to 46.2 in four traces of the same code. The steps held with the profiled execution shifted by 2.6 us: wave 0 predicted at 911.0, that is M + 15.8, found M + 16.1 (and 14.5 in the second execution, the warmer case of the first bound); wave 7 predicted M + 32.3, found 32.3, though wave 6 ahead of it was found 0.8 us early (29.7 instead of 30.5) and the step from it to wave 7 0.7 longer than counted; the second half of the projection at M + 38.2, found 38.3 (936.13); S at M + 45.3, found 45.4.

**Two steps under it were off.** The scores were to wait for the turned keys, M + 10.7. They waited for the exponentials of wave 3 and came at M + 11.1: the last small step of that wave's maxima (`L1300`) took 1.07 us instead of 0.17, since it was issued beside GpSimd's 905.29 to 907.56. I applied that hold-up only at the end of the kernel and in the quantisation. And batch 13's quantisation, for which I took 2.7 us or more, took 2.1 (0.75 for the scaling at 926.67): moved behind the residual, it meets no long operation of GpSimd, where before the scaling alone cost 1.74 us [rows 3]. The first was on the path, by 0.3 us: the turned keys, issued at 905.36, had landed after 3.2 us, at M + 10.7, and behind the scores TensorE ran without a stop to wave 0. The second was not.

**What made S earlier.** I named batch 13's product (3.5) and the cold burst (2.6) less the later start. The first is shown: put back, it costs 3.5 to 4.8 us at S, and 3.8 in the steady stretch from wave 7 on. For the second no net gain shows: from wave 7 to S the filling saves 2.3 us (15.4 without it, 13.1 with it), of which the projection itself is 1.3 (1.8 of clock, less the stop of 0.4), and wave 7 comes 0.7 to 2.9 us later for it. So the credit that I gave the clock, 2.6 us, was too large, and the sum came out because the later start was counted against it. In total the product's 3.8 us leave 0.7 of the mean 4.5, and no kernel attributes these.

**From S to the end.** Predicted 1.3 us shorter, found 1.6 (19.9 against 18.3). The 0.1 taken off for the later stores did not show: the span ends 2.5 us behind the last output operation, as before. The 8-bit half at S + 6.6 was found at S + 6.5, the last product's start S + 9.2 at 9.0, the outputs at S + 13.1 at 12.9: VectorE's four output halves take 5.55 us (950.55 to 956.10), not 5.7. The hold-up by GpSimd was the term on which a plain count would have gone wrong by 1.0, and the two kernels about it show it as a cause, not only as an order of times. The maximum from the extremes, to which I gave 0.5, is worth nothing here (the outputs come 0.2 us earlier with the old one).

**The rivals.** The first half of "warm all through" (wave 0 1.6 us earlier) is what the second execution did, though not by staying warm: its scores also came at M + 11.1, but the half clock fell on the 12 matmuls ahead of them (4.37 us), where a wait followed anyway (0.67 us, again for the exponentials), and not on the 12 behind (2.76 instead of 4.03). So it is the scatter of this kernel and not another case. "The gain stays in the waits" and "slower" did not happen in any trace; the clock was at half during the filling, as the slower rival feared, but had risen before the projection.

**The median.** The forecast is 1.7 us above it. The ending accounts for 5.3 to 6.8 us; the median difference of the first comparison is 7.0, of the second 6.7, and of the ratio with its interval 4.0 to 7.3. The rest, at most 1 or 2 us, is within the scatter ahead of M, and I have no reason for it beyond that.

## What to carry to other kernels

Look at what stands ahead of the chain that sets the end and that nothing there needs: one product of 3.6 us moved behind it was worth 3.8, more than any other edit here. Before shortening an operation, see which engine its successor contends with; a saving can end up in a wait that was hidden, and placing the other engine's work beside operations that it does not hold up, with less filling behind it, brought the outputs 2.1 us forward. Compare executions from a mark behind which the kernels differ, since the common part may scatter by more than the change is worth. And take several traces of the same code: a step that scatters by 2 us can't be judged by one.

## What the runs showed of the hardware

VectorE's 128x512 scaling of SBUF data took 0.49 us alone and 2.03 us beside a GpSimd addition of 2.35, ending 0.28 us behind it; moved away from it, 0.49. An addition of two SBUF operands beside the same bias took 2.28 instead of 0.69; the form with one PSUM operand kept its 0.74 in every trace, and a reduction of 1024 columns its 1.22 (938.88, beside the bias at 938.92). Even a step of 128x4 elements took 1.07 instead of 0.17, and wherever in the thirteen endings it took over 0.25 us, it ended 0.01 to 0.03 us behind an operation of GpSimd; steps of 128x1 kept 0.15 beside the bias. The Trainium skill (SBUF — State Buffer, section "Who interferes with whom") names the same division: reductions and forms with one SBUF input outside the two-port modes don't contend with GpSimd, two SBUF inputs and `tensor_scalar` can. The traces agree with each.

Not expected: the granted clock fell and rose at different places in executions of the same program, so that the same 12 matmuls took 2.75 or 4.37 us (batch 14's first projection in the two traces of the changed kernel, the longer one from the second).

```profile
903.95 2.75 PE L283 MATMUL pj<-wt,ot 128*128 128x512 f16 x12
```

```profile
896.58 4.37 PE L283 MATMUL pj<-wt,ot 128*128 128x512 f16 x12
```

This ending, with its stops of 2 to 4 us in TensorE, scatters by 1.3 us between these two traces, and up to S by 2.1 over the four of the same code; how much of that is the clock's is not worked out.
